# Attention and mixture-of-experts block: loops written out, casts and LayerNorm epsilon moved, a new order within the step on TensorE and VectorE

## Chip, cores and metric

One core of a Trainium2 chip runs the whole program. The metric is the device time of one execution in microseconds (us); lower is better. PE is TensorE (PEld its weight loads), ACT is ScalarE, DVE is VectorE, POOL is GpSimd, SP is SyncE, which issues transfers here.

## The reference, cut to what matters

```python
# x: (8, 512, 128), 16 heads of 64, 8 experts of width 512
x = x + attention(layernorm(x))        # rotary q and k, causal softmax, out projection
x = x + ffn(layernorm(x))              # shared GEGLU + the GEGLU of the argmax expert
def attention(x):
    q, k, v = x @ Wq + bq, *split(x @ Wkv + bkv)
    q, k = rope(q), rope(k)
    scores = where(causal, q @ k.T / 8, -inf)
    return softmax(scores) @ v @ Wo + bo
```

## The kernel before

All engines run their own instruction streams and meet at semaphores; nothing schedules them, so the order in the source is the order on each engine. Attention comes first, then the shared feed-forward with the routing, then the experts over sorted rows (39 tiles of 128 rows).

**Attention.** It runs over 8 batches of 512 tokens, each in 4 groups (`hg`) of 4 heads, each group in 12 steps (`t`): 3 query units `u` for each of the 4 heads, 384 steps in all. Unit 0 has query tiles 0 and 1 (score widths 128 and 256), unit 1 has tile 2 (384), unit 2 has tile 3 (512). Step n is a software pipeline; G is the running number of a group.

- PE: `scores(n+3)` (two products with `stack` and the causal mask through `ident_b`, into one of two banks of `ps_s`), `turn_p(n+1)` (transposes of the probabilities into `ps_pt`), then a piece of side work (a "chunk": projections for the next groups, transposes of the output, the out projection), and `values(n)`.
- ACT: `exp(n+2)` (`probs`, with the row sum), `pt_high(n+1)` (the float16 high part `pt_hi` out of `ps_pt`), then side work: the copies `ot_copy` at t = 1 and 2, `high(G, 0)` at t = 1 and `high(G, 1)` at t = 3 (the fp32r high part of the rotated keys and queries, `halves`), `v_first` at t = 4 and 5, biases at t = 8, 9, 10.
- DVE: `rowmax(n+3)` (`negmax` out of `ps_s`), `pt_low(n+1)` (the low part `pt_lo` = `ps_pt` - `pt_hi`), then side work.
- POOL: the products and sums of the rotary embedding, `k_low` and `q_low` (low parts in `halves`), and in hg = 1 the two LayerNorms: `rstd_of` and `rstd2_of` raise `veps` and `veps2` to -1/2, and `normalised` applies them.
- SP: `stack_head` copies `halves` into the four `stack` tiles by 16 transfers of 192 KB for each group, once `q_low` is done; the next group's `high` waits until these have landed.

The waits around this pipeline: `exp(n)` waits for `rowmax(n)` (`maxed`) and `turn_p(n-3)`; `scores(n)` for `exp(n-2)`, whose bank it takes; `turn_p(n)` for `exp(n)` and `pt_low(n-2)`; `pt_high(n)` for `turn_p(n)` and `values(n-3)`; `pt_low(n)` for `pt_high(n)`; `values(n)` for `pt_low(n)`.

The LayerNorm statistics are taken on DVE by `ln_stats`: at hg = 0, t = 3 for the next batch, at hg = 1, t = 4 for the second LayerNorm. Its last instruction adds epsilon to the variances (`veps`, 128x4).

**Loops.** On SP, POOL, ACT, DVE and PE the first seven batches are one hardware loop (`Fori(0, BATCH - 1)`), and the eighth is written out behind it. Inside the loop semaphore values are worked out in registers. The shared feed-forward has loops over 3 pairs of batches, the experts loops over 4 turns of 8 row tiles, each with the last one written out.

Of the kernel before, what the change touches and what calls it, by code (L numbers as in the profile page):

```python
# [16 lines left out]
P = 128  # L17
# [22 lines left out]
RING = 8  # L40
# [48 lines left out]
def attention(nc, ctx, x, wqk, wv, wo, bqk, bv, bo, tables, x_res, xn2, logits, xt2_all, zeros_to, consts):  # L89
# [81 lines left out]
    with ExitStack() as pctx:  # L171
# [80 lines left out]
        def _(sp):  # L252
# [60 lines left out]
            with sp.Fori(0, BATCH - 1) as b:  # L313
                batch(b, False)
            batch(BATCH - 1, True)
# [6 lines left out]
        def _(pool):  # L322
# [14 lines left out]
            def rstd2_of(b):  # L337
                pool.wait_ge(ln2, 13 * b + 9)
                nc.gpsimd.tensor_tensor(rstd2[:, :], veps2[:, :], mhalf[:, :], ALU.pow).then_inc(ln2_rstd, 1)
# [78 lines left out]
            with pool.Fori(0, BATCH - 1) as b:  # L418
                batch(b, False)
            batch(BATCH - 1, True)  # L420
# [3 lines left out]
        def _(act):  # L424
# [72 lines left out]
            def batch(b, last):  # L497
                for hg in range(NG):
                    tail = last and hg == NG - 1
                    G = NG * b + hg + 1  # L500
                    for t in range(STEPS):
# [8 lines left out]
                        if not tail:  # L510
# [44 lines left out]
            with act.Fori(0, BATCH - 1) as b:  # L555
                batch(b, False)
            batch(BATCH - 1, True)
# [5 lines left out]
        def _(dve):  # L563
# [8 lines left out]
            def ln_stats(slot, n, stats, mv, veps, ln, shrink=1.0):  # L572
# [6 lines left out]
                for t in range(QT):  # L579
                    nc.vector.bn_aggr(mv[:, t, :], stats[:, t, :]).then_inc(ln, 1)  # L580
                dve.wait_ge(ln, 13 * n + 8)
# [115 lines left out]
            def batch(b, last):  # L697
                for hg in range(NG):
                    tail = last and hg == NG - 1
                    g = NG * b + hg  # L700
                    for t in range(STEPS):
# [3 lines left out]
                        if not (last and j + 3 >= BSTEPS):  # L705
                            rowmax(BSTEPS * b + j + 3, j + 3)
# [21 lines left out]
                        if hg == 1:  # L728
                            if t == 4:
                                dve.wait_ge(resd, b + 1)  # L730
                                nc.vector.memset(wait_pad[:, :], 0.0)
                                ln_stats(b, b, stats2, mv2, veps2, ln2)
                        if hg == 2 and t == SLOT_OF[LG]:
                            take_logits(b, chunk_at(b, hg, LG, last))
                        if hg == 0 and t == 3 and not last:
                            ln_stats(b + 2, b + 1, stats, mv, veps, ln, X_UP ** -2)
# [4 lines left out]
            ln_stats(1, 0, stats, mv, veps, ln, X_UP ** -2)  # L741
# [45 lines left out]
            with dve.Fori(0, BATCH - 1) as b:  # L787
                batch(b, False)
            batch(BATCH - 1, True)
# [6 lines left out]
            ln_stats(BATCH, BATCH, stats2, mv2, veps2, ln2)  # L796
# [5 lines left out]
        def _(pe):  # L802
# [88 lines left out]
            def scores(n, j, g):  # L891
# [5 lines left out]
                for i, cols in tiles_of(u):  # L897
                    out = ps_s[:, j % 2, cols]
                    q0, w = i * P, (i + 1) * P
                    nc.tensor.matmul(out, st[:, 1, q0:q0 + P], st[:, 0, 0:w], start=True, stop=False)  # L900
                    nc.tensor.matmul(out, st[:, 2, q0:q0 + P], st[:, 0, 0:w], start=False, stop=False)  # L901
                    last = nc.tensor.matmul(out[:, i * P:w], ident_b[:, :], causal[:, :], start=False, stop=True)  # L902
# [98 lines left out]
            with pe.Fori(0, BATCH - 1) as b:  # L1001
                batch(b, False)
            batch(BATCH - 1, True)
# [15 lines left out]
def mixture(nc, ctx, x_res, xn2, logits, xt2_all, routed, base, w_shared, w_experts, consts, out):  # L1019
# [103 lines left out]
    def _(sp):  # L1123
# [12 lines left out]
        def pair(k, last):  # L1136

            for v in range(2):
                b = 2 * k + v
                if not last:  # L1140

                    e_off = sp.snap((b + 2) * (P * WALL))
                    x_off = sp.snap((b + 3) * (P * SEQ))
# [6 lines left out]
            for v in range(2):  # L1150
                b = 2 * k + v
                dst, src = base[bass.ds(b * SEQ, SEQ), :], x_res[:, bass.ds((b + 1) * QT, QT), :]
                if not last:
                    d_off, s_off = sp.snap(b * (SEQ * EMB)), sp.snap((b + 1) * (QT * EMB))
                    full = x_res[:, 0:QT, :]
                    dst = bass.AP(tensor=base.tensor, offset=d_off, ap=[[EMB, P], [P * EMB, QT], [1, EMB]])
# [520 lines left out]
```

## Time and profile before

| | us |
|---|---|
| median of 3 runs | 1189.43 |
| lowest and highest | 1186.6, 1190.98 |
| profiled execution, own time | 1195.63 |
| its span | 1193.8 |
| PE, DVE, ACT, POOL busy | 987.6, 859.9, 769.9, 715.6 |

The profiled execution is 6.2 us above the median; its span is 1.8 us shorter than its time. The casts of `pt_high` mark the 384 steps of attention. A busy share is an average over stages with different limits, so the stages are read by their waits.

### The profile page before, as it was taken

How to read it: one execution, taken by the hardware profiler on the slowest of the kernel's cores; microseconds unless marked ns; L12 is line 12 of the kernel's file. 1: busy time of each engine (PE TensorE's matmuls, PEld its weight loads, DVE VectorE, ACT ScalarE, POOL GpSimd, SP SyncE). 2: the span in 40 equal slices, each digit the busy share in tenths (PEclk: the TensorE clock that was granted, in tenths of full speed). 3: DMA queues.
4: the chain of work that ended last, by engine and by line, in shares of the span. 5: the costliest groups of instructions: out<-in, count | busy, mean ns of one | idle time of the engine just before them, and what ended most of it. 6: DMA issues, size and time to landing. Idle time of an engine off the chain costs nothing. (4 is left out here: it accounts for less than half of the span.)

```text
span 1193.8 us, 28331 instructions
## 1 busy us (share of the span) xinstructions
PE 987.6 (83%) x9149; PEld 772.7 (65%) x9150; DVE 859.9 (72%) x1750; ACT 769.9 (64%) x1932; POOL 715.6 (60%) x436
## 2 busy tenths in 40 slices
PE   3578978898888989889898978998994788687985
PEld 2466766776676767667676766776772566376774
DVE  5767768777876887788688868787784777455553
ACT  4467867786776878678687867888771465233332
POOL 3458557575865675587668557676700757445554
PEclk9689989899998999899899989999895798799997
DMA  6865545665555466557545655764543233111110
GB/s 219 160 140 125 116 109 122 152 133 119 122 129 109 107 134 145 113 125 159 110 108 124 137 112 121 162 129 107 131 100 124 92 112 114 51 47 47 54 48 9
DMA packets 71710, 136.58 MB, mean 114 GB/s; under 512 B 13169, under 2 KB 32503, under 8 KB 71313
## 3 DMA queue, kind: packets, MB, share of 16 engines
q1 hardware_dynamic: 68048, 128.39, 47.5%
q0 software_dynamic: 3520, 6.32, 1.8%
q8 instruction: 87, 1.43, 0.5%
q14 instruction: 55, 0.44, 0.1%
HBM read 20.85 MB, written 11.70 MB: 27 GB/s over the span
## 5 line engine op out<-in xcount | busy, mean ns | idle before, releaser
L480 ACT ACTIVATE probs<-ps_s,negmax 128x128 f32<-128x128 f32 (+3 forms) x512 | 270.8, 535 | 78.7 <-DVE negmax L648 58.1
L654 DVE TENSOR_TENSOR pt_lo<-ps_pt,pt_hi 128x384 f16<-128x384 f32 (+1 forms) x384 | 229.2, 597 | 105.3 <-ACT pt_hi L488 104.6
L648 DVE TENSOR_REDUCE negmax<-ps_s 128x1 f32<-128x128 f32 (+3 forms) x512 | 236.7, 483 | 76.6 <-PE ps_s L902 75.6
L900 PE MATMUL ps_s<-stack 128*128 128x128 f32 (+3 forms) x512 | 209.7, 411 | 80.1 <-ACT probs L480 53.2
L488 ACT CAST pt_hi<-ps_pt 128x384 f16<-128x384 f32 (+1 forms) x384 | 199.2, 519 | 86.3 <-PE ps_pt L910 83.7
L910 PE MATMUL ps_pt<-ident,probs 128*128 128x128 f32 x1280 | 215.9, 285 | 0.0
L924 PEld LDWEIGHTS ps_o<-v_parts,pt_hi 128*128 128x128 f16 x2560 | 153.9, 100 | 91.9 <-DVE pt_lo L654 38.5
L924 PE MATMUL ps_o<-v_parts,pt_hi 128*128 128x64 f16 x2560 | 169.1, 196 | 28.1 <-DVE pt_lo L654 27.9
L372 POOL TENSOR_TENSOR prod<-qa_half,rope 128x1024 f32<-128x1024 f32 x30 | 71.1, 2370 | 198.4 <-ACT qa_half L465 198.4
L380 POOL TENSOR_TENSOR rot<-prod 128x1024 f32<-128x1024 f32 x62 | 146.5, 2380 | 43.3 <-DVE prod L607 40.9
L901 PE MATMUL ps_s<-stack 128*128 128x128 f32 (+3 forms) x512 | 170.4, 333 | 0.0
L365 POOL TENSOR_TENSOR prod<-k_half,rope 128x1024 f32<-128x1024 f32 x64 | 151.5, 2392 | 23.5 <-ACT k_half L459 23.2
L900 PEld LDWEIGHTS ps_s<-stack 128*128 128x128 f32 x512 | 103.5, 202 | 88.9 <-ACT probs L480 56.7
L924 PE MATMUL ps_o<-v_parts,pt_lo 128*128 128x64 f16 x1280 | 156.3, 195 | 2.4 <-issue 2.4
L910 PEld LDWEIGHTS ps_pt<-ident,probs 128*128 128x128 f32 x1280 | 142.2, 148 | 0.0
L902 PE MATMUL ps_s<-causal,ident_b 128*128 128x128 bf16 x512 | 121.5, 237 | 0.0
L924 PEld LDWEIGHTS ps_o<-v_parts,pt_lo 128*128 128x128 f16 x1280 | 118.5, 100 | 0.0
L480 ACT ACTIVATION_READ_ACCUMULATOR probs<-ps_s,negmax 128x1 f32 x512 | 107.4, 210 | 0.0
L901 PEld LDWEIGHTS ps_s<-stack 128*128 128x128 f32 x512 | 103.4, 202 | 0.0
L902 PEld LDWEIGHTS ps_s<-causal,ident_b 128*128 128x128 bf16 x512 | 51.1, 100 | 64.0 <-issue 57.8
L452 ACT CAST halves<-rot 128x1024 fp32r<-128x1024 f32 x64 | 68.1, 1064 | 33.0 <-DMA stack<-halves 16.7
L390 POOL TENSOR_TENSOR halves<-rot,halves 128x1024 fp32r<-128x1024 f32 x31 | 73.1, 2359 | 17.2 <-ACT halves L452 16.2
(186 smaller groups left out, 2167.0 us busy)
## 6 DMA issues: line engine op xcount, KB each, us to landing
stack<-halves SPq DMA_DIRECT2D x512, 192.0 KB, 3.9
w_raw<-w_experts_dram SPq DMA_DIRECT2D x8, 768.0 KB
routed<-zero_row SPq DMA_DIRECT2D x1, 2515.5 KB, 21.7
rows<-routed SPq DMA_DIRECT2D x39, 64.5 KB
xn<-xn_t SPq DMA_DIRECT2D x9, 256.0 KB, 4.0
xt_all<-xt SPq DMA_DIRECT2D x9, 256.0 KB, 3.6
rope<-rope_dram SPq DMA_DIRECT2D x1, 2048.0 KB, 9.5
xt_raw<-xt_all SPq DMA_DIRECT2D x8, 256.0 KB, 2.7
```

The lines of the kernel that those rows point to most:

```text
L365: nc.gpsimd.tensor_tensor(prod[:, 0, ab, :, :], k_half[:, ab:ab + 1, :].broadcast_to([P, 2, SEQ]), rope[:, 0, ab, :, :], ALU.mult).then_in ...
L380: nc.gpsimd.tensor_tensor(rot[:, kq, :, :], prod[:, kq, 0, :, :], prod[:, kq, 1, :, :], ALU.add).then_inc(radd, 1)
L390: nc.gpsimd.tensor_tensor(halves[:, :, 2, :], rot[:, 1, :, :], halves[:, :, 1, :].bitcast(F32), ALU.subtract).then_inc(rlo, 1)
L480: last = nc.scalar.activation(probs[u][:, cols], ps_s[:, j % 2, cols], ACT.Exp, bias=negmax[:, par, i, h:h + 1], accum_out=rowsum[:, par, ...
L488: nc.scalar.copy(pt_hi[u][:, :, :].rearrange("p k q -> p (k q)"), ps_pt[:, j % 2, 0:len(UNITS[u]) * P]).then_inc(pthi, 1)
L648: last = nc.vector.tensor_reduce(negmax[:, par, i, h:h + 1], ps_s[:, j % 2, cols], AX_X, ALU.max, negate=True)
L654: nc.vector.tensor_tensor(pt_lo[u][:, :, :].rearrange("p k q -> p (k q)"), ps_pt[:, j % 2, 0:len(UNITS[u]) * P], pt_hi[u][:, :, :].rearran ...
L900: nc.tensor.matmul(out, st[:, 1, q0:q0 + P], st[:, 0, 0:w], start=True, stop=False)
L901: nc.tensor.matmul(out, st[:, 2, q0:q0 + P], st[:, 0, 0:w], start=False, stop=False)
L902: last = nc.tensor.matmul(out[:, i * P:w], ident_b[:, :], causal[:, :], start=False, stop=True)
L910: last = nc.tensor.transpose(ps_pt[:, j % 2, k * P:(k + 1) * P], probs[u][:, k * P:(k + 1) * P], ident[:, :])
L924: last = nc.tensor.matmul(out, pt[:, blk, :], v_parts[:, par, v, k, h * DHEAD:(h + 1) * DHEAD], start=(k == 0 and pt is pt_hi[u] and v == ...
```

## The change

- Every `Fori` is written out in Python, so the instruction streams have no branches and semaphore values are constants (except the experts' weights, which are still picked by a register). POOL's turns were written out before.
- ACT: `high(G, 0)` goes from t = 1 to t = 2, `high(G, 1)` from t = 3 to t = 4.
- The addition of epsilon goes from DVE into `rstd_of` and `rstd2_of` on POOL, except for the first and the last LayerNorm.
- PE: a step begins with `turn_p(n+1)` and then has `scores(n+3)`; for unit 0 both tiles' products come before both masks.
- DVE: `pt_low(n+1)` comes before `rowmax(n+3)`.

```diff
-            with dve.Fori(0, BATCH - 1) as b:
-                batch(b, False)
-            batch(BATCH - 1, True)
+            for b in range(BATCH):
+                batch(b, b == BATCH - 1)
...
             def rstd_of(b):
+                if 0 < b:
+                    pool.wait_ge(ln, 13 * b + 8)
+                    nc.gpsimd.tensor_scalar(veps[:, :], mv[:, :, 1], EPS, X_UP ** -2, ALU.add, ALU.mult).then_inc(ln, 1)
                 pool.wait_ge(ln, 13 * b + 9)
...
-                            if t == 1:
+                            if t == 2:
                                 high(G, 0, False)
-                            if t == 3:
+                            if t == 4:
                                 high(G, 1, False)
...
-                        if not (last and j + 3 >= BSTEPS):
-                            rowmax(BSTEPS * b + j + 3, j + 3)
                         if t == 0:
                             normalise(g - 1, 1)
                         if not (last and j + 1 >= BSTEPS):
                             pt_low(BSTEPS * b + j + 1, j + 1)
+                        if not (last and j + 3 >= BSTEPS):
+                            rowmax(BSTEPS * b + j + 3, j + 3)
...
+                        if not (last and j + 1 >= BSTEPS):
+                            turn_p(n + 1, j + 1)
                         if not (last and j + 3 >= BSTEPS):
                             scores(n + 3, j + 3, g + (t + 3) // STEPS)
-                        if not (last and j + 1 >= BSTEPS):
-                            turn_p(n + 1, j + 1)
```

On DVE, steps 1 to 3 of the first group, before (L654 is the low part, L648 the row maximum, L676 a side copy):

```order
L654 TENSOR_TENSOR pt_lo<-ps_pt,pt_hi 128x512
L674 ISA
L676 TENSOR_TENSOR ot_lo<-ps_m,ot_hi 128x2x256
L646 REGISTER_ALU
L648 TENSOR_REDUCE negmax<-ps_s 128x1
L654 TENSOR_TENSOR pt_lo<-ps_pt,pt_hi 128x384
L674 REGISTER_ALU
L676 TENSOR_TENSOR ot_lo<-ps_m,ot_hi 128x2x256
L646 REGISTER_ALU
L648 TENSOR_REDUCE negmax<-ps_s 128x1 x2
```

In the changed kernel the same place reads so (L659 is the low part, L653 the row maximum, L681 the side copy):

```order
L659 TENSOR_TENSOR pt_lo<-ps_pt,pt_hi 128x512
L653 TENSOR_REDUCE negmax<-ps_s 128x1
L681 TENSOR_TENSOR ot_lo<-ps_m,ot_hi 128x2x256
L659 TENSOR_TENSOR pt_lo<-ps_pt,pt_hi 128x384
L653 TENSOR_REDUCE negmax<-ps_s 128x1
L681 TENSOR_TENSOR ot_lo<-ps_m,ot_hi 128x2x256
L659 TENSOR_TENSOR pt_lo<-ps_pt,pt_hi 128x384
L653 TENSOR_REDUCE negmax<-ps_s 128x1 x2
```

The row maximum of a step, which stood ahead of the step's low part, now stands behind it; the side work is the last of the step in both.

On ACT, steps 1 to 3 of the same group, before (L480 is the exponential, L488 the high part of the transposed probabilities, L494 `ot_copy`, L452 `high`):

```order
L480 ACTIVATE probs,rowsum<-ps_s,negmax 128x256
L486 REGISTER_ALU
L488 CAST pt_hi<-ps_pt 128x512
L493 ISA
L494 CAST ot_hi<-ps_m 128x2x256
L448 ISA
L451 REGISTER_ALU
L452 CAST halves<-rot 128x2x512
L480 ACTIVATE probs,rowsum<-ps_s,negmax 128x384
L486 REGISTER_ALU
L488 CAST pt_hi<-ps_pt 128x384
L493 REGISTER_ALU
```

In the changed kernel (L484, L492, L498, L456, and L476 for `v_first`), through step 4:

```order
L484 ACTIVATE probs,rowsum<-ps_s,negmax 128x256
L492 CAST pt_hi<-ps_pt 128x512
L498 CAST ot_hi<-ps_m 128x2x256
L484 ACTIVATE probs,rowsum<-ps_s,negmax 128x384
L492 CAST pt_hi<-ps_pt 128x384
L498 CAST ot_hi<-ps_m 128x2x256
L456 CAST halves<-rot 128x2x512
L484 ACTIVATE probs,rowsum<-ps_s,negmax 128x512
L492 CAST pt_hi<-ps_pt 128x384
L484 ACTIVATE probs,rowsum<-ps_s,negmax 128x128
```

The exponential and the cast keep their order; `high` stands one step later.

## Rows read from the trace of the kernel before

**Rows 1.** Casts of `pt_high`: count, shortest, median, longest ns, first and last start.

```profile
L488 ACT CAST pt_hi<-ps_pt x384: 464/478/644, 47.2 to 893.7; 128x384 f16<-128x384 f32 x128, 128x512 f16<-128x512 f32 x64
```

**Rows 2.** Windows, attention: length, busy us of each engine, clock, DMA share, GB/s.

```profile
47.00:894.00 847.00, 748.66 (x7961) 584.54 (x7961) 657.01 (x1356) 638.00 (x1695) 545.94 (x258) 0.95 0.58 126
```

**Rows 3.** Waits over the span: who waited for whom, total us, times, longest.

```profile
DVE pt_lo L654 <- ACT pt_hi L488: 104.6, 168, 2.4
...
ACT pt_hi L488 <- PE ps_pt L910: 83.7, 95, 6.4
...
PE ps_s L900 <- DMA stack<-halves: 6.3, 4, 5.3
```

**Rows 4.** Timeline of ACT: start, length us, instruction, idle time before it.

```profile
298.31 0.69 ACT L480 ACTIVATE probs<-ps_s,negmax 128x512 f32<-128x512 f32 x1 [0.75 <-DVE negmax L648]
...
303.53 0.57 ACT L480 ACTIVATE probs<-ps_s,negmax 128x384 f32<-128x384 f32 x1
...
304.10 0.47 ACT L488 CAST pt_hi<-ps_pt 128x384 f16<-128x384 f32 x1
...
305.97 1.09 ACT L452 CAST halves<-rot 128x1024 fp32r<-128x1024 f32 x1
306.92 0.41 ACT L480 ACTIVATE probs<-ps_s,negmax 128x128 f32<-128x128 f32 x1
...
307.72 0.63 ACT L488 CAST pt_hi<-ps_pt 128x512 f16<-128x512 f32 x1
...
313.35 0.69 ACT L480 ACTIVATE probs<-ps_s,negmax 128x512 f32<-128x512 f32 x1 [3.01 <-DVE negmax L648]
```

**Rows 5.** Timeline of DVE in the same group (hg = 1).

```profile
301.91 0.68 DVE L654 TENSOR_TENSOR pt_lo<-ps_pt,pt_hi 128x512 f16<-128x512 f32 x1
...
304.60 0.56 DVE L654 TENSOR_TENSOR pt_lo<-ps_pt,pt_hi 128x384 f16<-128x384 f32 x1 [0.82 <-ACT pt_hi L488]
...
305.70 0.61 DVE L648 TENSOR_REDUCE negmax<-ps_s 128x1 f32<-128x128 f32 x2
306.23 0.55 DVE L654 TENSOR_TENSOR pt_lo<-ps_pt,pt_hi 128x384 f16<-128x384 f32 x1
306.69 0.74 DVE L694 SCALAR_TENSOR_TENSOR x_res<-ps_m,o_down,x_res 128x512 f32 x1
307.35 0.55 DVE L648 TENSOR_REDUCE negmax<-ps_s 128x1 f32<-128x384 f32 x1
...
309.59 0.29 DVE L576 BATCH_NORM_STATS2 stats<-x_res 128x6 f32 x1
...
310.91 1.82 DVE L582 TENSOR_SCALAR veps<-mv 128x4 f32<-128x4 f32 x1
312.64 0.68 DVE L648 TENSOR_REDUCE negmax<-ps_s 128x1 f32<-128x512 f32 x1
```

**Rows 6.** Timeline of POOL in hg = 1.

```profile
306.94 1.02 POOL L335 TENSOR_TENSOR rstd<-veps,mhalf 128x4 f32<-128x4 f32 x1
...
310.35 2.35 POOL L390 TENSOR_TENSOR halves<-rot,halves 128x1024 fp32r<-128x1024 f32 x1
```

**Rows 7.** Timeline of ACT: `high(G, 0)` of hg = 2, 3 and the next batch's 0.

```profile
544.09 1.04 ACT L452 CAST halves<-rot 128x1024 fp32r<-128x1024 f32 x1 [1.13 <-DMA stack<-halves]
...
568.29 1.05 ACT L452 CAST halves<-rot 128x1024 fp32r<-128x1024 f32 x1 [1.19 <-POOL rot L380]
...
597.59 1.06 ACT L452 CAST halves<-rot 128x1024 fp32r<-128x1024 f32 x1
```

**Rows 8.** Timeline of PE: a batch's end, a half-clock stretch, an expert turn's end.

```profile
271.76 0.32 PE L900 MATMUL ps_s<-stack 128*128 128x128 f32 x1 [3.89 <-issue]
...
227.28 0.67 PE L900 MATMUL ps_s<-stack 128*128 128x384 f32 x1
...
230.83 0.65 PE L900 MATMUL ps_s<-stack 128*128 128x512 f32 x1
...
1103.39 0.47 PE L1545 MATMUL ps_x<-ident,rows 128*128 128x128 f32 x1 [2.01 <-issue]
```

More of the change, by code:

```diff
@@ L417, in _ @@
             rotate(1, 0)
-            with pool.Fori(0, BATCH - 1) as b:
-                batch(b, False)
-            batch(BATCH - 1, True)
+            for b in range(BATCH):
+                batch(b, b == BATCH - 1)
             rstd2_of(BATCH)
@@ L554, in _ @@
             pt_high(0, 0)
-            with act.Fori(0, BATCH - 1) as b:
-                batch(b, False)
-            batch(BATCH - 1, True)
+            for b in range(BATCH):
+                batch(b, b == BATCH - 1)
             for c in range(2):
@@ L786, in _ @@
             dve.wait_ge(in_x, 16)
-            with dve.Fori(0, BATCH - 1) as b:
-                batch(b, False)
-            batch(BATCH - 1, True)
+            for b in range(BATCH):
+                batch(b, b == BATCH - 1)
             normalise(NG * BATCH - 1, 1)
@@ L897, in scores @@
                 for i, cols in tiles_of(u):
[L898 removed]
                     q0, w = i * P, (i + 1) * P
[L900 to L902 removed]
+                    for part in (1, 2):
+                        nc.tensor.matmul(ps_s[:, j % 2, cols], st[:, part, q0:q0 + P], st[:, 0, 0:w], start=(cols.start == 0 and part == 1),
+                                         stop=False, skip_group_check=True)
+                for i, cols in tiles_of(u):
+                    last = nc.tensor.matmul(ps_s[:, j % 2, cols][:, i * P:(i + 1) * P], ident_b[:, :], causal[:, :], start=False,
+                                            stop=True, skip_group_check=True)
                 last.then_inc(scored, 1)
@@ L1000, in _ @@
             turn_p(0, 0)
-            with pe.Fori(0, BATCH - 1) as b:
-                batch(b, False)
-            batch(BATCH - 1, True)
+            for b in range(BATCH):
+                batch(b, b == BATCH - 1)
             ends = NG * BATCH
@@ L1152, in pair @@
                 dst, src = base[bass.ds(b * SEQ, SEQ), :], x_res[:, bass.ds((b + 1) * QT, QT), :]
[L1153 to L1156, printed above, removed]
-                    src = bass.AP(tensor=full.tensor, offset=s_off, ap=[list(a) for a in full.ap])
-                else:
-                    dst = dst.rearrange("(t p) e -> p t e", p=P)
+                dst = dst.rearrange("(t p) e -> p t e", p=P)
                 if last and v == 1:
@@ L1163, in pair @@
                 sp.dma_start(dst, src).then_inc(based, 16)
-        with sp.Fori(0, PAIRS - 1) as k:
-            pair(k, False)
-        pair(PAIRS - 1, True)
+        for k in range(PAIRS):
+            pair(k, k == PAIRS - 1)
         for v in range(FIRST_ROWS, RING):
             sp.dma_start(rows[:, v, :], routed[v * P:(v + 1) * P, :]).then_inc(rin[v], 16)
-        with sp.Fori(1, TURNS - 1) as k:
+        for k in range(1, TURNS - 1):
             for v in range(RING):
-                src = bass.AP(tensor=routed.tensor, offset=sp.snap((RING * k + v) * (P * ROW)), ap=[[ROW, P], [1, ROW]])
+                first = (RING * k + v) * P
                 sp.wait_ge(outd[v], 16 * k)
-                sp.dma_start(rows[:, v, :], src).then_inc(rin[v], 16)
+                sp.dma_start(rows[:, v, :], routed[first:first + P, :]).then_inc(rin[v], 16)
         for v in range(LAST):
@@ L1283, in _ @@
         gelu(1, 1)
-        with act.Fori(0, PAIRS - 1) as k:
-            pair(k, False)
-        pair(PAIRS - 1, True)
+        for k in range(PAIRS):
+            pair(k, k == PAIRS - 1)
         def row_high(j, v):
@@ L1315, in _ @@
         turned_high(0, 0)
-        with act.Fori(0, TURNS - 1) as k:
-            turn(k, False)
-        turn(TURNS - 1, True)
+        for k in range(TURNS):
+            turn(k, k == TURNS - 1)
     @block.vector
@@ L1422, in _ @@
         multiply(1, 1)
-        with dve.Fori(0, PAIRS - 1) as k:
-            pair(k, False)
-        pair(PAIRS - 1, True)
+        for k in range(PAIRS):
+            pair(k, k == PAIRS - 1)
         add_shared(BATCH - 1)
@@ L1463, in _ @@
         turned_low(0, 0)
-        with dve.Fori(0, TURNS - 1) as k:
-            turn(k, False)
-        turn(TURNS - 1, True)
+        for k in range(TURNS):
+            turn(k, k == TURNS - 1)
     @block.tensor
@@ L1529, in _ @@
         pe.wait_ge(zero, 1)
-        with pe.Fori(0, PAIRS - 1) as k:
-            pair(k, False)
-        pair(PAIRS - 1, True)
+        for k in range(PAIRS):
+            pair(k, k == PAIRS - 1)
         turn_y(BATCH - 1, 1)
@@ L1599, in _ @@
         turn_hidden(0, 0)
-        with pe.Fori(0, TURNS - 1) as k:
-            turn(k, False)
-        turn(TURNS - 1, True)
+        for k in range(TURNS):
+            turn(k, k == TURNS - 1)
 def build(nc, t, out):
```

21 lines of the change are left out of this document (13 added, 8 removed).

## The prediction

> **What bounds the kernel now.** I read the casts of `pt_high` first, because they count the steps: 384 of them start between 47.2 and 893.7 us [rows 1], so attention takes 846.5 us for 383 intervals, 2.21 us each, and is 71% of the span. Then the windows of that stretch: PE is busy 748.66 of 847 us [rows 2], 1.95 us for each step, so no engine is full all the time and the steps also wait. Then the waits: the longest in the pipeline are DVE's low part for ACT's high part (104.6 us) and ACT's high part for PE's transposes (83.7 us) [rows 3]. Each is harmless only while something else is on time. Last the timelines, for what one engine's order lets the next one do.
>
> Two facts of the old order matter. First, DVE waits for the high part with the row maximum of step n+3 already behind it. So ACT's next exponential never depends on the low part of its own step. Second, the groups are paced by a slower circle: `high` to `high` of the next group is 24.2 us (544.09 to 568.29), with the first waiting for the transfers to land and the second for POOL [rows 7]. That is 2.02 us a step; where a batch ends it is 29.3 us (568.29 to 597.59).
>
> **The change part by part.**
>
> *DVE's order, the term that decides.* In the new order the row maximum of n+3 stands behind the low part of n+1, which waits for the cast of n+1, which stands on ACT behind the exponential of n+2. And the exponential of n+3 waits for that row maximum. So exp(n+2), cast(n+1), low part(n+1), row maximum(n+3), exp(n+3) are one chain, and it goes round once in every step. Before, the same four pieces went round once in two steps (row maximum n+3 stood behind the low part of n), about 1.2 us a step, which never bound.
>
> Its length is added up from start-to-start distances where instructions overlap on one engine. A handover costs 0.03 us both ways: the cast ends at 304.10 + 0.47 = 304.57 and the low part starts at 304.60; the row maximum ends at 312.64 + 0.68 = 313.32 and the exponential starts at 313.35 [rows 4, 5].
>
> - Steps with t = 0, 3, 6, 9: exponential of 512 0.69 (298.31), cast 0.47, handover 0.03, low part of 384 to the next instruction 0.46 (306.23 to 306.69, a start 0.09 before its end), row maxima of unit 0 0.61, handover 0.03: 2.29.
> - t = 1, 4, 7, 10: unit 0's two exponentials 0.80 (306.92 to 307.72), cast of 512 0.63, 0.03, low part of 512 0.59 (0.68 less the same 0.09), row maximum of 384 0.55, 0.03: 2.63.
> - t = 2, 5, 8, 11: exponential of 384 0.57 (303.53 to 304.10), cast 0.47, 0.03, low part 0.46, row maximum of 512 0.68, 0.03: 2.24 [rows 4, 5].
>
> Three steps take 7.16 us, 2.39 a step. That is more than PE needs (1.95) and more than the `high` circle asks for (2.02), so it binds everywhere. 383 steps make 914 us.
>
> *Side work on top of it.* ACT is free while DVE does its half, 1.2 to 1.3 us, and DVE while ACT does its half, 1.1 to 1.5 us. One side instruction of 0.6 to 0.75 us or q's product fits. Two do not always: at t = 2 ACT has `ot_copy`, about a cast's 0.47, and the moved `high` 0.95 (305.97 to 306.92), 1.42 us in 1.3; at t = 4 `v_first` and the other `high` come together, about the same. I take 0.3 us a group, 32 groups: 9 us. In hg = 1, t = 4, DVE has a low part of v and the statistics, 309.59 to 310.91 = 1.32 [rows 5], 0.6 more, into 1.1 us: 0.8 us in each of 8 batches, 6 us.
>
> *The casts later.* Before, `high(G, 0)` waited about 1.1 us in many groups [rows 7]; that wait goes, but with the new chain binding it would have gone anyway, so I pay nothing for it. What it delays is POOL's low parts and SP's transfers: `q_low` now ends near the start of step 6, the first head's four transfers take some 6 us, and the scores that need them come in step 9. That fits in 2.39 us steps, except in hg = 1, where POOL has the LayerNorms in between.
>
> *Epsilon on POOL.* DVE gets rid of 1.82 us (310.91), which ended together with POOL's `q_low` (310.35 + 2.35 = 312.70) and made ACT wait 3.01 us [rows 4 to 6]. The shortest that the old kernel shows for a 128x4 operation of POOL is 1.02 us [rows 6]; that one now stands ahead of `q_low` and pushes hg = 1's transfers back. Between nothing (hidden) and 1.8 us a batch I take 0.8, 6 us. The saved 1.82 is not subtracted, because the new chain was built without it.
>
> The Trainium skill, "SBUF — State Buffer", section "SBUF: two separate sides", says that VectorE and GpSimd lock a shared port pair for a whole instruction. The rows agree (a 128x4 operation lasts 1.82 us and ends with POOL's), and no number here depends on it.
>
> *Loops.* At a batch's end PE stood 3.89 us with the releaser "issue" [rows 8], and `high` to `high` took 29.3 for 24.2 us. This goes, six times. It is not subtracted either: the 914 us are counted from durations, without any batch ends. Register instructions go with it, ahead of waits that are longer. In the experts' turns PE stood 2.01 us at a turn's end [rows 8], with three such ends; with what follows each I take 8 us off, between 0 and 15.
>
> *PE's order.* Transposes first brings the cast's input 0.8 us earlier and the row maximum's later. In the new chain both have slack: exp(n+1) is over more than a whole DVE half before exp(n+2) starts. Nothing is counted. The masks' order in unit 0 is the same work.
>
> *Start and end.* In the first batch one wait for the `stack` transfers was 5.3 us [rows 3]. Its transfers start later now (the cast at t = 4): 6 us on top of the even pace, between 3 and 9. The last two steps have no row maximum: 3 us less.
>
> **Sum.** 914 + 9 + 6 + 6 + 6 - 3 = 938 us for attention's 383 steps, against 846.5: 91.5 more. The experts give 8 back: 83.5 more. On the profiled execution's 1195.6 that is 1279; it lay 6.2 us above the median, so against the median of 1189.4 I predict 1273 us, 7.0% slower. The pieces of the chain are known to about 0.03 us, 0.05 a step in all, so 19 us either way; the experts and the start add some 10.
>
> **Rivals.**
>
> *B, the chain does not bind, and the batch ends pay: faster.* If the row maximum would have to wait for PE's scores anyway (they now come after the transposes), or if the handovers were shorter, the groups would stay at the `high` circle. Six batch ends give 6 x 5.1 = 31 us, the experts 8: 1189 - 39 = 1150. It decides when the chain is below 2.02 us a step; by the rows it is 2.39, and nothing in them shortens one of the four pieces. For it speaks that ACT's wait for the high parts' transposes (83.7 us in all) goes.
>
> *C, the chain binds, and the clock falls as well: slower still.* PE will be idle some 0.4 us in every step. In the old trace the granted clock was at its lower level (1.2 GHz) after PE had stood for 2.70 or 3.89 us, and a step with a projection then took 3.55 us (227.28 to 230.83) [rows 8]; over attention the mean was 0.95 [rows 2], 2.4 GHz for most of it. If a quarter of the steps ran so, 96 x (3.55 - 2.39) = 111 us on top: 1384. With a tenth, 44 us: 1317. The old rows show no stretch with many short pauses, so they can't exclude it. The Trainium skill ("TensorE: Matmul & The Clock Gate"), section "A second HAM failure mode: psum-queue depth-cycling", tells of a kernel whose frequent small pauses made the clock swing between its levels. By that rule C's larger time would come out; the trace neither agrees nor disagrees.
>
> *D, the written-out code is short of instructions.* The last batch was already written out, and there PE had no long "issue" stand at its start. Even at 5 us a batch it would give 40 more: 1313.
>
> **How the numbers follow.** The forecast has 0.78, B 0.10, C 0.09, D 0.03. The range for 8 in 10 takes the forecast's own bounds, 1273 less 29 and more 29, and reaches up to C with a tenth of the steps and D: 1242 to 1320. A measurement of this kernel can tell about 0.5% from no change: slower 0.88, within 0.5% 0.02, faster 0.10.
>
> **What would show it.** In the profile after: DVE's low part waits for the high part in nearly all 384 steps, and in sum over 200 us; the row maximum waits for PE almost never; ACT's exponential waits for the row maximum in nearly all steps, 250 us or more in all; the casts of `pt_high` lie 2.3 to 2.6 us apart, and 383 intervals take about 938 us; `high` waits for neither transfers nor POOL; there is no PE stand of 3 us at a batch's end; `veps` on POOL takes about 1 us. Wrong would be: row maxima that wait for PE (then PE's order matters), steps of 2.0 us (B), steps above 3 us with the clock at half (C), or waits named "issue" in the middle of a batch (D).

## The result, and the profile after

| | before | after |
|---|---|---|
| median of 10 runs | 1190.21 us (1183.03 to 1201.7) | 1270.55 us (1266.08 to 1274.29) |
| ratio to before, 95% interval | | 1.0674 (1.0638 to 1.0710) |
| profiled execution, its own time | 1195.63 us | 1271.16 us |
| its span | 1193.8 us | 1269.4 us |
| attention: first to last cast of `pt_high` | 846.5 us | 925.7 us |
| from the last cast to the end | 300.1 us | 296.2 us |

The changed kernel is 6.7% slower; 1273 us were forecast. A ratio leaves out executions that lie more than 1.5% above the fastest of their kernel, so it can differ from the quotient of the two medians. All of the loss is in attention: its 383 steps take 79.2 us more, and what follows gives 3.9 back. The row of the casts, which answers to [rows 1]:

```profile
L492 ACT CAST pt_hi<-ps_pt x384: 466/474/585, 47.5 to 973.2; 128x384 f16<-128x384 f32 x128, 128x512 f16<-128x512 f32 x64
```

That is 925.7 / 383 = 2.417 us a step, and the cast itself is no slower (median 474 ns, before 478). Busy time hardly moved either. The page's first rows and the windows of attention and of what follows (us, busy us of PE, PEld, DVE, ACT and POOL, granted clock, DMA share, GB/s), which answer to [rows 2]:

```profile
PE 984.4 (78%) x9149; PEld 751.5 (59%) x9149; DVE 839.9 (66%) x1735; ACT 763.0 (60%) x1932; POOL 721.6 (57%) x451
...
PEclk9799999999999999999999999999998589889897
```

```profile
47.00:985.00 938.00, 753.56 (x8001) 568.03 (x7999) 643.14 (x1353) 632.14 (x1697) 551.96 (x273) 0.99 0.53 113
973.80:1269.40 295.60, 220.72 (x1109) 177.21 (x1109) 172.51 (x337) 112.42 (x210) 152.73 (x161) 0.84 0.24 71
```

The first window ends 12 us behind the last cast. Cut at 974.00, PE works 746.94 us in 927, 81%; before it was 748.66 in 847. No engine has more work but POOL, by 6 us, and the clock is better than before (0.99 against 0.95), yet the stretch is longer. So the time is in waits, and they say whose. The longest waits of the span (total us, times, longest), which answer to [rows 3]:

```profile
ACT probs L484 <- DVE negmax L653: 295.2, 318, 3.7
DVE pt_lo L659 <- ACT pt_hi L492: 287.3, 375, 2.7
PEld ps_pt L918 <- ACT probs L484: 210.5, 354, 1.2
PE ps_pt L918 <- ACT probs L484: 167.7, 351, 1.1
```

The first of them was, in the kernel before:

```profile
ACT probs L480 <- DVE negmax L648: 58.1, 64, 3.7
```

ACT waits for DVE and DVE waits for ACT, each for close to 290 us, in 318 and in 375 of the 384 steps. Two engines that wait for each other in turn are the sign of a circle: neither is late because of its work. In the page's table of groups two rows show who does not wait any more (idle time before the group, and its releaser, at the end):

```profile
L653 DVE TENSOR_REDUCE negmax<-ps_s 128x1 f32<-128x128 f32 (+3 forms) x512 | 235.7, 481 | 3.5 <-PE ps_s L909 3.5
L492 ACT CAST pt_hi<-ps_pt 128x384 f16<-128x384 f32 (+1 forms) x384 | 196.0, 510 | 2.6 <-PE ps_pt L918 2.6
```

The row maximum had waited 75.6 us for PE's scores (the row below, from the page of before) and the cast 83.7 us for PE's transposes; both now find PE's result ready.

```profile
L648 DVE TENSOR_REDUCE negmax<-ps_s 128x1 f32<-128x128 f32 (+3 forms) x512 | 236.7, 483 | 76.6 <-PE ps_s L902 75.6
```

The circle can be followed in the timelines (start, length, instruction, idle time before it). ACT's, answering to [rows 4]:

```profile
400.33 0.37 ACT L484 ACTIVATE probs<-ps_s,negmax 128x128 f32<-128x128 f32 x1 [1.16 <-DVE negmax L653]
...
400.69 0.46 ACT L484 ACTIVATE probs<-ps_s,negmax 128x256 f32<-128x256 f32 x1
...
401.13 0.58 ACT L492 CAST pt_hi<-ps_pt 128x512 f16<-128x512 f32 x1
401.60 0.60 ACT L498 CAST ot_hi<-ps_m 128x512 f16<-128x512 f32 x1
402.94 0.58 ACT L484 ACTIVATE probs<-ps_s,negmax 128x384 f32<-128x384 f32 x1 [0.74 <-DVE negmax L653]
...
403.51 0.47 ACT L492 CAST pt_hi<-ps_pt 128x384 f16<-128x384 f32 x1
403.87 0.60 ACT L498 CAST ot_hi<-ps_m 128x512 f16<-128x512 f32 x1
404.35 1.07 ACT L456 CAST halves<-rot 128x1024 fp32r<-128x1024 f32 x1
405.29 0.71 ACT L484 ACTIVATE probs<-ps_s,negmax 128x512 f32<-128x512 f32 x1
```

And DVE's, answering to [rows 5]:

```profile
401.75 0.69 DVE L659 TENSOR_TENSOR pt_lo<-ps_pt,pt_hi 128x512 f16<-128x512 f32 x1 [0.26 <-ACT pt_hi L492]
402.36 0.55 DVE L653 TENSOR_REDUCE negmax<-ps_s 128x1 f32<-128x384 f32 x1
402.82 0.68 DVE L681 TENSOR_TENSOR ot_lo<-ps_m,ot_hi 128x512 f16<-128x512 f32 x1
404.01 0.56 DVE L659 TENSOR_TENSOR pt_lo<-ps_pt,pt_hi 128x384 f16<-128x384 f32 x1 [0.51 <-ACT pt_hi L492]
404.49 0.68 DVE L653 TENSOR_REDUCE negmax<-ps_s 128x1 f32<-128x512 f32 x1
405.08 0.68 DVE L681 TENSOR_TENSOR ot_lo<-ps_m,ot_hi 128x512 f16<-128x512 f32 x1
```

Read them as one thread. ACT's exponentials from 400.33, its cast at 401.13 ends at 401.71; DVE's low part starts 0.04 later, at 401.75; the row maximum behind it ends at 402.91; ACT's next exponential starts 0.03 later, at 402.94. From 400.33 to 402.94 are 2.61 us, one step, and the thread has no gap. Next to it there is room: `ot_hi` and `ot_lo` run while the other engine has its half. At 405.29 no wait is shown: there `ot_hi` and the moved `high` together filled ACT's free half, and the exponential started 0.12 after the row maximum's end at 405.17. That is the side work that overflows.

POOL has the new epsilon, answering to [rows 6]:

```profile
436.85 0.19 POOL L335 TENSOR_SCALAR veps<-mv 128x4 f32<-128x4 f32 x1
437.12 1.02 POOL L337 TENSOR_TENSOR rstd<-veps,mhalf 128x4 f32<-128x4 f32 x1
...
440.50 2.35 POOL L395 TENSOR_TENSOR halves<-rot,halves 128x1024 fp32r<-128x1024 f32 x1
```

It takes 0.19 us. The stands of PE at the batches' ends, of which [rows 8] showed one (3.89 us), are gone, and `high` waits for neither transfers nor POOL any more, as it did in [rows 7]. What stands out on PE instead is a short pause in nearly every step (351 times); one of them:

```profile
280.35 0.55 PE L918 MATMUL ps_pt<-ident,probs 128*128 128x128 f32 x3 [0.64 <-ACT probs L484]
```

### The profile page after: what moved, and what is told of

Same layout as the page of the kernel before. It is cut to its first block and busy times, and to the rows that moved or that the text cites. A ratio compares the mean times of both kernels' runs of the same rounds, so it can differ in the third digit from the quotient of the medians.

```text
span 1269.4 us, 25932 instructions
## 1 busy us (share of the span) xinstructions
PE 984.4 (78%) x9149; PEld 751.5 (59%) x9149; DVE 839.9 (66%) x1735; ACT 763.0 (60%) x1932; POOL 721.6 (57%) x451
## 5 line engine op out<-in xcount | busy, mean ns | idle before, releaser
L484 ACT ACTIVATE probs<-ps_s,negmax 128x128 f32<-128x128 f32 (+3 forms) x512 | 268.9, 528 | 295.2 <-DVE negmax L653 295.2
L659 DVE TENSOR_TENSOR pt_lo<-ps_pt,pt_hi 128x384 f16<-128x384 f32 (+1 forms) x384 | 231.1, 602 | 287.3 <-ACT pt_hi L492 287.3
L918 PE MATMUL ps_pt<-ident,probs 128*128 128x128 f32 x1280 | 225.4, 291 | 168.0 <-ACT probs L484 167.7
L906 PE MATMUL ps_s<-stack 128*128 128x128 f32 (+3 forms) x1024 | 260.4, 356 | 16.0 <-DVE wo_lo L787 10.9
L918 PEld LDWEIGHTS ps_pt<-ident,probs 128*128 128x128 f32 x1280 | 134.5, 142 | 210.6 <-ACT probs L484 210.5
L653 DVE TENSOR_REDUCE negmax<-ps_s 128x1 f32<-128x128 f32 (+3 forms) x512 | 235.7, 481 | 3.5 <-PE ps_s L909 3.5
L492 ACT CAST pt_hi<-ps_pt 128x384 f16<-128x384 f32 (+1 forms) x384 | 196.0, 510 | 2.6 <-PE ps_pt L918 2.6
L932 PE MATMUL ps_o<-v_parts,pt_hi 128*128 128x64 f16 x2560 | 164.9, 194 | 4.4 <-DVE pt_lo L659 1.2
L906 PEld LDWEIGHTS ps_s<-stack 128*128 128x128 f32 x1024 | 146.7, 194 | 18.7 <-issue 11.0
L395 POOL TENSOR_TENSOR halves<-rot,halves 128x1024 fp32r<-128x1024 f32 x31 | 73.0, 2355 | 64.0 <-ACT halves L456 64.0
L484 ACT ACTIVATION_READ_ACCUMULATOR probs<-ps_s,negmax 128x1 f32 x512 | 101.2, 198 | 0.0
L390 POOL TENSOR_TENSOR halves<-rot,halves 128x1024 fp32r<-128x1024 f32 x31 | 73.1, 2357 | 46.2 <-ACT halves L456 46.2
L909 PE MATMUL ps_s<-causal,ident_b 128*128 128x128 bf16 x512 | 96.3, 229 | 0.0
L909 PEld LDWEIGHTS ps_s<-causal,ident_b 128*128 128x128 bf16 x512 | 39.6, 98 | 61.0 <-issue 54.9
L1211 POOL DMA_INDIRECT out_dram<-res,rows x39 | 39.7, 1018 | 53.3 <-DVE res L1443 45.5
L456 ACT CAST halves<-rot 128x1024 fp32r<-128x1024 f32 x64 | 68.0, 1062 | 0.9 <-DVE rot L770 0.9
```

Source lines behind the costliest of these rows:

```text
L390: nc.gpsimd.tensor_tensor(halves[:, :, 3, :], rot[:, 0, :, :], halves[:, :, 0, :].bitcast(F32), ALU.subtract).then_inc(rlo, 1)
L395: nc.gpsimd.tensor_tensor(halves[:, :, 2, :], rot[:, 1, :, :], halves[:, :, 1, :].bitcast(F32), ALU.subtract).then_inc(rlo, 1)
L484: last = nc.scalar.activation(probs[u][:, cols], ps_s[:, j % 2, cols], ACT.Exp, bias=negmax[:, par, i, h:h + 1], accum_out=rowsum[:, par, ...
L492: nc.scalar.copy(pt_hi[u][:, :, :].rearrange("p k q -> p (k q)"), ps_pt[:, j % 2, 0:len(UNITS[u]) * P]).then_inc(pthi, 1)
L653: last = nc.vector.tensor_reduce(negmax[:, par, i, h:h + 1], ps_s[:, j % 2, cols], AX_X, ALU.max, negate=True)
L659: nc.vector.tensor_tensor(pt_lo[u][:, :, :].rearrange("p k q -> p (k q)"), ps_pt[:, j % 2, 0:len(UNITS[u]) * P], pt_hi[u][:, :, :].rearran ...
```

## The experiments

Theory A: the new order on DVE closes a circle that goes round in every step (exponential, cast, low part, row maximum), and everything else in the change is small beside it or hidden behind it. Rivals: PE's new order or the later casts make the loss (P); the loss needs several parts together (S); the loss comes from the clock or from fetching written-out code (C, D of the prediction). In the expectations, theory 1 is A, theory 2 is P, and theory 3 is that DVE's order does harm by itself, with no circle. All times are medians; "ratio" is to the kernel before on the same chip, with its 95% interval. Experiments 1 to 4 shared one chip (before: 1188.53), 5, 7, 8 and 9 another (1178.62), and 6 and 10 to 12 a third (1182.08). Across these groups compare the ratios. Attention and the groups of 12 steps are read from the starts of the `pt_high` casts in each profile.

### 1. DVE's order alone, in the kernel before

```diff
-                        if not (last and j + 3 >= BSTEPS):
-                            rowmax(BSTEPS * b + j + 3, j + 3)
...
                             pt_low(BSTEPS * b + j + 1, j + 1)
+                        if not (last and j + 3 >= BSTEPS):
+                            rowmax(BSTEPS * b + j + 3, j + 3)
```

> The kernel before with DVE's order alone changed: the low part of n+1 ahead of the row maximum of n+3; loops, casts, epsilon and TensorE's order as before. Theory 1 (the chain exponential, cast, low part, row maximum goes round once a step): steps of 2.4 us as in the changed kernel (its groups take 28.9 us), plus the batch ends and the epsilon on DVE: 1285 to 1310 us. Theory 2 (transposes first on TensorE is what slows the changed kernel, by delaying the scores): the time stays near 1190.

1296.61 us, ratio 1.101 (1.0875 to 1.1144). One exchange of two calls costs 10%. The loops, PE's order, the casts and the epsilon are those of before, so P and S fall: the exchange is enough. The row of the casts and the two waits of this run:

```profile
L488 ACT CAST pt_hi<-ps_pt x384: 466/469/587, 47.3 to 1001.0; 128x384 f16<-128x384 f32 x128, 128x512 f16<-128x512 f32 x64
```

```profile
DVE pt_lo L654 <- ACT pt_hi L488: 300.7, 341, 4.2
ACT probs L480 <- DVE negmax L648: 288.5, 344, 3.7
```

The same pair of waits as in the changed kernel. Attention takes 953.7 us, 107.2 more than before and 28.0 more than in the changed kernel. The groups inside a batch take 28.8 us (changed kernel 28.92), 29.6 in hg = 1, and the six that begin behind a loop's jump back 32.6 to 34.4. Together these six are 27.9 us longer than six of 28.8: the looped ends cost this kernel what the changed one has saved.

### 2 and 3. DVE's order back, in the changed kernel; then PE's too

Experiment 2 takes the exchange back in the changed kernel:

```diff
+                        if not (last and j + 3 >= BSTEPS):
+                            rowmax(BSTEPS * b + j + 3, j + 3)
...
                             pt_low(BSTEPS * b + j + 1, j + 1)
-                        if not (last and j + 3 >= BSTEPS):
-                            rowmax(BSTEPS * b + j + 3, j + 3)
```

> The changed kernel with the row maximum ahead of the low part again; everything else as changed. Theory 1: the chain goes round once in two steps again, the pace falls to what the transfers of the stack tiles or TensorE allow (24.2 us a group before), batch ends are gone: 1140 to 1165 us. Theory 2: stays within 15 us of 1270.

1153.82 us, ratio 0.978 (0.9653 to 0.9908). The expectation by A was 1140 to 1165, by P near 1270. The loss is gone and turned into a gain; the ratio of changed kernel to this one is 1.0674 / 0.978 = 1.091, so the exchange costs 9.1% here (10% in experiment 1). The casts and the waits:

```profile
L492 ACT CAST pt_hi<-ps_pt x384: 465/478/622, 47.3 to 857.3; 128x384 f16<-128x384 f32 x128, 128x512 f16<-128x512 f32 x64
```

```profile
DVE negmax L653 <- PE ps_s L909: 139.0, 108, 5.2
...
ACT probs L484 <- DVE negmax L653: 61.5, 110, 3.7
...
PE ps_s L906 <- DMA stack<-halves: 55.3, 31, 3.5
DVE pt_lo L659 <- ACT pt_hi L492: 42.8, 82, 1.3
```

ACT's wait for the row maximum falls from 295.2 to 61.5 us and DVE's for the high part from 287.3 to 42.8. Attention takes 810.0 us, 115.7 less. What is late instead is the row maximum, behind PE's scores (139.0 us), and those behind the transfers of `stack` (55.3 us). I read that as the `high` circle again: 23.8 to 25.1 us a group and once 26.8, and 26.7 to 29.4 in hg = 1 of the first seven batches.

Experiment 3 is experiment 2 with PE's order and the masks of before as well (cut; the lines of the masks are left out here):

```diff
-                        if not (last and j + 1 >= BSTEPS):
-                            turn_p(n + 1, j + 1)
                         if not (last and j + 3 >= BSTEPS):
                             scores(n + 3, j + 3, g + (t + 3) // STEPS)
+                        if not (last and j + 1 >= BSTEPS):
+                            turn_p(n + 1, j + 1)
```

> The changed kernel with both orders back (TensorE: scores first, masks per tile; DVE: row maximum first); loops written out, casts later and epsilon on POOL stay. Theory 1: about as the kernel with only DVE's order back, 1140 to 1165 us, the difference between the two being what TensorE's order is worth by itself. Theory 2: much faster than that one, which stays near 1270.

1161.21 us, ratio 0.9832 (0.9709 to 0.9956). With experiment 2's median within 0.6% and the intervals overlapping, PE's order is worth nothing that this comparison can show. Experiment 12 asks once more with more runs.

### 4. The loops alone, in the kernel before

```diff
-            with pe.Fori(0, BATCH - 1) as b:
-                batch(b, False)
-            batch(BATCH - 1, True)
+            for b in range(BATCH):
+                batch(b, b == BATCH - 1)
```

(The same in the other four engines' programs, and in the experts' turns.)

> The kernel before with its loops written out and nothing else. From the trace of before: six batch ends of attention at 5.1 us each and three turn ends of the experts, together 31 + 8: 1150 us. If other waits take the place of the batch ends (the stack transfers pace the groups anyway), 1170 to 1190.

1155.55 us, ratio 0.9801 (0.969 to 0.9912): by the medians 33 us less than before on that chip, by the ratio 2.0%, some 24 us. The expectation was 1150. Attention takes 813.3 us, 33.2 less than in the profiled execution of before. That one has six batch ends behind which its loop jumps back; the six groups that begin there took 29.5 to 31.0 us and take 24.4 to 25.9 now, 5.3 us less each, 31.8 together. The seventh, behind which the last batch was written out already, was 25.5 and is 25.2. Rival D is gone with it: the written-out code costs no fetching that can be seen.

The waits of this kernel for the transfers are short, on PE above all, and that matters for experiment 6:

```profile
ACT halves L450 <- DMA stack<-halves: 27.3, 16, 2.9
...
PE ps_s L902 <- DMA stack<-halves: 8.1, 5, 6.2
```

### 5. Break the circle at another place: the cast ahead of the exponential

In the changed kernel DVE keeps its new order, and ACT casts step n+1 before it makes the exponential of n+2.

```diff
-                        if not (last and j + 2 >= BSTEPS):
-                            exp(BSTEPS * b + j + 2, j + 2)
                         if not (last and j + 1 >= BSTEPS):
                             pt_high(BSTEPS * b + j + 1, j + 1)
+                        if not (last and j + 2 >= BSTEPS):
+                            exp(BSTEPS * b + j + 2, j + 2)
```

> The changed kernel with ACT's order turned round: the cast of n+1 ahead of the exponential of n+2; DVE keeps the low part first, TensorE the transposes first. Theory 1: the chain once a step needs both orders, ACT's exponential ahead of the cast and DVE's low part ahead of the row maximum. With the cast first, the exponential runs while DVE works, and a step is bounded by exponential, transposes and cast, 0.68 + 0.55 + 0.51 and handovers, about 1.9 us: 1140 to 1200 us in all. Theory 3 (DVE's order is bad by itself, because the row maximum is late for whatever reason): stays at 1250 or above.

1165.77 us, ratio 0.9916 (0.9881 to 0.9950). With DVE's harmful order kept and one exchange on ACT, the kernel is 0.8% faster than before. So it is not the order of DVE as such: the two orders together close the circle. What is left is a looser one, through the transposes:

```profile
DVE pt_lo L659 <- ACT pt_hi L492: 159.6, 204, 2.7
ACT pt_hi L492 <- PE ps_pt L918: 127.3, 209, 2.1
```

The cast of n+1 now waits for PE, which waits for the exponential of the same step. Groups take 25.2 to 26.3 us (26.7 to 28.1 in hg = 1), between experiment 2's 24.7 (median outside hg = 1) and the changed kernel's 28.92: 2.1 us a step, where 1.9 had been expected.

### 8 and 9. Lengthen one piece of the circle

A row maximum over 128 columns that nobody reads is added ahead of each real one, in the changed kernel (8) and in experiment 2 (9) (cut; `pad_max` is a new tile):

```diff
+                nc.vector.tensor_reduce(pad_max[:, n:n + 1], ps_s[:, j % 2, 0:P], AX_X, ALU.max, negate=True)
                 for i, cols in tiles_of(u):
```

> The changed kernel with one more operation on DVE ahead of each row maximum: a maximum over the first 128 scores into a column nobody reads. Theory 1: it lies in the chain and costs its start-to-start length in all 384 steps, 0.2 to 0.3 us each, 77 to 115 us: 1345 to 1385 us. If the chain has any slack, less.

> The same extra operation in the kernel that differs from the changed one only in having the row maximum ahead of the low part (1153.8 us without it). Theory 1: the chain goes round once in two steps there and DVE waits for the scores 139 us in all, so at most half the cost shows: 1155 to 1200 us.

| | without | with | difference |
|---|---|---|---|
| changed kernel (8) | 1270.55 us | 1334.84 us, ratio 1.1356 (1.1294 to 1.1417) | 64.3 us |
| DVE's order back (9) | 1153.82 us | 1155.73 us, ratio 0.983 (0.9779 to 0.9882) | 1.9 us |

(The two differences are between chips; by the ratios they are 6.8% and 0.5% of the kernel before. In the profiles attention takes 68.1 us more with the circle, 993.8 against 925.7, and 9.6 more without it, 819.6 against 810.0.) The added work is the same in both. Experiment 8's row of it, then 9's:

```profile
L653 DVE TENSOR_REDUCE pad_max<-ps_s 128x1 f32<-128x128 f32 x384 | 107.8, 281 | 3.3 <-PE ps_s L911 3.3
```

```profile
L653 DVE TENSOR_REDUCE pad_max<-ps_s 128x1 f32<-128x128 f32 x384 | 109.1, 284 | 110.9 <-PE ps_s L911 109.5
```

With the circle the added work is paid at its start-to-start distance, 0.28 us less an overlap of 0.08: three steps of 7.18 us become 2.57 + 2.63 + 2.57 = 7.77, 0.20 a step. Without the circle most of it disappears in the 110 us that DVE waits for PE anyway. The expectation of 8 was 1345 to 1385, and the result lies 10 us below its lower end. Its upper end put the instruction in at its whole length; its lower end had the right distance, 0.20, but in all 384 steps (77 us). In steps 3 to 5 of a group, which side work on ACT had already stretched to 2.45 us, it added only 0.14, so attention grew by 68.1. Behind the last cast this run took 290.9 us, 5.3 less than the changed kernel, a spread that this stretch shows in other runs too.

### 7. What the epsilon on POOL is worth

Experiment 4 with the epsilon on POOL (cut; the second LayerNorm's is added to `rstd2_of` in the same way):

```diff
             def rstd_of(b):
+                if 0 < b:
+                    pool.wait_ge(ln, 13 * b + 8)
+                    nc.gpsimd.tensor_scalar(veps[:, :], mv[:, :, 1], EPS, X_UP ** -2, ALU.add, ALU.mult).then_inc(ln, 1)
...
-                                ln_veps(b, mv2, veps2, ln2, 1.0)
...
-                            ln_veps(b + 1, mv, veps, ln, X_UP ** -2)
```

> The kernel before with loops written out and epsilon on POOL; casts at t = 1 and 3 and both orders as before. With loops alone (1155.6 us) step 6 of hg = 1 takes 4.97 us and step 5 of hg = 0 2.84, where DVE's epsilon waits for POOL. If that is worth what it shows, 2 to 3 us a batch: 1130 to 1145. If the stack transfers, which wait for POOL, take it back: 1150 to 1160.

1145.08 us, ratio 0.9759 (0.9689 to 0.9829), against 0.9801 for the loops alone; the intervals overlap, so the gain of some 0.4% is not certain. (The time lies at the edge of the first branch of the expectation, on a chip where the kernel before is 10 us faster as well, so it does not choose between them.) The steps tell more; the numbers are medians over the batches. In hg = 1 the step in which DVE had its epsilon shrinks from 4.97 to 2.94 us, and step 9 of the same group grows from 2.18 to 4.38, waiting for the transfers of `stack`: all of it is given back three steps later, because the same group has another limit. In hg = 0, step 5, which shrinks from 2.84 to 1.51, nothing takes its place at once, and attention as a whole is some 9 us shorter (804.5 against 813.3).

### 6 and 10. What the later casts are worth

Experiment 6 is experiment 4 with the casts later; experiment 10 is experiment 2 with the casts where they were before.

```diff
-                            if t == 1:
+                            if t == 2:
                                 high(G, 0, False)
-                            if t == 3:
+                            if t == 4:
                                 high(G, 1, False)
```

> The kernel before with loops written out and the casts of `high` at t = 2 and 4; epsilon on DVE, both orders as before. With loops alone it was 1155.6 us. If the wait of `high` at t = 1 (about 1 us in many groups) were a gain to be had: 1130 to 1140. If a later cast only starts the stack transfers later, so that the scores of step 9 wait for them (as in the kernel with both orders back, 61 us of waits of TensorE for these transfers): 1155 to 1170.

> The changed kernel with DVE's order back and the casts back at t = 1 and 3; loops written out, epsilon on POOL, transposes first on TensorE. It differs from the one at 1153.8 us by the casts alone. If the casts later cost time through the transfers: 1138 to 1148. If the casts are indifferent: 1150 to 1157.

Experiment 6: 1155.04 us, ratio 0.9788 (0.9732 to 0.9844), the same as without it (0.9801). Experiment 10: 1150.38 us, ratio 0.9755 (0.9699 to 0.9811), against 0.978 with the late casts, also not told apart. The later casts gain or lose nothing that these comparisons can show; they move a wait. Experiment 6's row, beside 8.1 us in experiment 4:

```profile
PE ps_s L902 <- DMA stack<-halves: 53.9, 32, 3.6
```

ACT hardly waits for the transfers before its cast (5.1 us, 27.3 in experiment 4), and PE waits for the transfers behind it instead, 32 times in 32 groups.

### 11 and 12. A version that beats both

Experiments 2 and 7 point at hg = 1, where POOL makes the rows of the LayerNorm ahead of q's low part, on which the transfers wait. Experiment 11 is experiment 10 with that order turned:

```diff
                 k_low(G)
+                q_low(G)
                 if norm is not None:
                     norm_rows(norm)
-                q_low(G)
```

> The kernel with the casts early, and POOL's LayerNorm of the next batch behind `q_low` instead of ahead of it, so that the transfers of the stack tiles start about 4.4 us earlier in hg = 1. If these transfers are what holds hg = 1 (step 9 of hg = 1 took 4.4 us with epsilon on POOL): 2.4 us a batch less or more, 17 to 25 us below the one with the casts early: 1115 to 1130. If something else is late at once: within 5 us of it.

1125.16 us, ratio 0.9534 (0.9477 to 0.959): 4.7% faster than before and 2.2% faster than experiment 10 on the same chip. In the first seven batches, where POOL has this work, the groups with hg = 1 take 22.7 to 25.0 us instead of 25.7 to 30.3, and their step 9 takes 2.05 us instead of 4.43 (median). Attention takes 785.8 us instead of 808.7. PE's weight loads for the scores wait less for the transfers; experiment 10's row and then 11's:

```profile
PEld ps_s L906 <- DMA stack<-halves: 20.4, 9, 4.0
```

```profile
PEld ps_s L906 <- DMA stack<-halves: 4.4, 2, 4.0
```

Experiment 12 adds PE's order and masks of before (the edit of experiment 3).

> The same as the one before, with TensorE's order (scores first) of the kernel before. The difference of the two is what TensorE's new order is worth where nothing else holds the step: -7 to +7 us, as 1153.8 against 1161.2 was with the casts late.

1124.74 us, ratio 0.9536 (0.9479 to 0.9592), the same as 11 to 0.04%. PE's order is worth nothing here either.

## Why the prediction was right, point by point

- **The circle (914 us for 383 steps): right.** Three successive steps were put at 7.16 us. In the changed kernel casts of the undisturbed steps lie 2.37, 2.43 and 2.38 us apart, 7.18. The sum over three holds to 0.3%, the single steps do not, since the three terms were counted between exponentials; between those, the step put at 2.63 us is 2.61 in the timeline above. Experiments 1, 2, 5, 8 and 9 show that it is a circle, that it binds, and which two orders close it.
- **Side work (0.3 us a group): right.** A group takes 28.92 us, 4 x 7.18 = 28.72 plus 0.20. The overflow is where it was put, in the steps of ACT's `ot_hi` with `high` and of `v_first` with the other `high`; 32 groups make 6.4 us for 9.
- **hg = 1, DVE's statistics (6 us) and POOL's epsilon (6 us): too much.** A group of hg = 1 takes 29.39 us, 0.47 more, 3.8 us in 8 batches where 12 were counted. All of it is the statistics': they hold up one low part, which starts at 440.83, 0.54 behind the end of its cast (439.79 + 0.50) instead of 0.03 to 0.04.

```profile
440.63 0.28 DVE L583 BATCH_NORM_AGGREGATE mv<-stats 128x2 f32<-128x6 f32 x3
440.83 0.52 DVE L659 TENSOR_TENSOR pt_lo<-ps_pt,pt_hi 128x384 f16<-128x384 f32 x1
```

  That is 0.5 us a batch, for 0.8 predicted. By this account nothing is left for the epsilon on POOL: it takes 0.19 us, where the nearest row that the prediction had was the power's 1.02.
- **Start (6 us): too much.** The first group takes 29.35 us, 0.4 more than the others. The 5.3 us wait of [rows 3] did not grow with later transfers; the longest of PE's waits for `stack` is 1.65 us now. At 2.4 us a step the transfers have more time.
- **End (-3 us): right in kind, too large.** The last group has 11 intervals, since 384 casts have 383 between them, and they take 25.1 us, 1.4 less than the 26.5 of the same steps elsewhere. Nearly all of it is the last interval, 1.22 us.
- **Experts (-8 us): not shown.** Behind the last cast 3.9 us were gained, but the same stretch took 291.9 us with the loops in experiment 1, and 293.8 and 288.2 without them in experiments 2 and 4 on the same chip, so a gain of this size does not stand clear of the spread. The stand of 2.01 us at a turn's end is gone; two others named "issue" there, 2.84 and 2.65 us before, are still 2.83 and 2.63.
- **Together.** Attention was put at 938 us and took 925.7. In its place by these measurements: 28.92 x 383 / 12 = 923.0, plus 3.8 and 0.4, less 1.4, is 925.8. The terms that were too large (12 us net in attention) and the too large gain of the experts (4 us) partly cancel: the span grew by 75.6 us against 83.5 predicted. That the median came out only 2.5 us off has a second reason, which is luck: the profiled execution of before lay 5.4 us above its median of ten and that of after 0.6, so the medians lie 4.8 us further apart than the profiled executions, and the median of before is 0.8 us higher over ten runs than over the three that the forecast started from.
- **Loops, not subtracted: right.** The gain exists (experiment 4: 2.0%, 5.3 us at each of six batch ends), and it also exists under the circle (experiment 1's attention takes 28.0 us more than the changed kernel's). It was already left out of a sum made from durations; subtracting it would have counted it twice.
- **Casts later and PE's order at nothing: right.** Experiments 6 and 10, 3 and 12 show no worth of either with DVE's old order. With the circle closed neither was taken out by itself; experiment 1 has the circle without both, at 2.40 us a step inside a batch for the changed kernel's 2.41.
- **Rival B (the circle does not bind, 1150 us)** gave the right time for the kernel without the exchange: experiments 2, 4 and 10 lie at 1150 to 1156 us. It failed in its condition, that shorter handovers or PE's scores would keep the circle from binding: the handovers are 0.03 to 0.04 us, and the row maximum waits 3.5 us for PE in the whole span.
- **Rival C (the clock falls as well): refuted.** PE pauses 351 times for the exponentials, 167.7 us in all, up to 1.1 us, and the granted clock over attention is 0.99 (before 0.95). The Trainium skill, "TensorE: Matmul & The Clock Gate", section "A second HAM failure mode: psum-queue depth-cycling", describes frequent small pauses that make the clock swing: by that rule C's larger time would have come, and the trace does not agree for pauses of this size. Before, the clock fell behind stands of 2.70, 3.89 and 2.15 us (the last ends at 331.68; from 332 to 336 the clock is 0.70), and it stayed up behind others of 2.11 and 2.12. The changed kernel's PE has no stand above 1.65 us in attention. With the loops alone written out its mean over attention is 0.96, with DVE's exchange alone 0.97.
- **Rival D (code fetch): refuted** by experiment 4.

## What to carry to other kernels

Write down, for each engine that works through its instructions in order, which instruction stands behind each wait, and follow the arrows until they close; count how many steps one turn of the circle moves forward. The same four instructions ask for 1.2 us a step when a turn takes two steps (an estimate, half of the 2.4; it never bound) and cost 2.4 when it takes one, and neither the busy shares nor a single wait of the old profile warns of it. A pair of engines that wait for each other by about the same sum in nearly every step is how it looks afterwards. And before a freed wait is counted as a gain, look for the next limit of that same group: the later casts only moved a wait, and in hg = 1 so did the epsilon, until POOL's order was put right for the transfers.

## What was not expected of the hardware

- The clock: one core whose PE was busy 81% of attention (746.94 of 927 us), with 351 pauses of at most 1.1 us for the exponentials, was granted the full 2.4 GHz level for nearly all of it (0.99 in the mean).
- POOL: a `tensor_scalar` with an addition and a multiplication on 128x4 takes 0.19 us, where the power on the same shape takes 1.02. On DVE the same `tensor_scalar` took between 0.17 and 1.85 us in the kernel before, 1.82 where it ended together with POOL's low part of q [rows 5, 6].
- Writing out the loops took 5.3 us out of each of the six groups that began behind a loop's jump back (experiment 4). That is more than PE was seen to stand there before, 3.82 to 4.71 us.
